# Linear attention and a routed mixture of experts on one core: routing, value projections and the bias rearranged across engines

### What does this kernel compute?

```python
x = L0_attn_x                                  # 16 x 256 tokens of 128 numbers
xn = layernorm(x)
# attention: 16 heads of 8, 32 features a head
q, k, v = split(xn @ w_qkv)
q_prime = exp(z_q - max(z_q)); z_q = q @ proj  # and k_prime likewise
kv = einsum('bhtf,bhtd->bhfd', k_prime, v); k_sum = sum(k_prime, over t)
out = (q_prime @ kv) / (q_prime . k_sum + 1e-6)
attention = out @ w_out + b_out
# routing: 8 experts, three Sinkhorn iterations, the two best
scores = (xn @ router_w.T + router_b) / max(temperature, 0.1)
gates = sinkhorn(scores)                       # rows and columns normalised in turn, 3 times
topk_vals, topk_idx = top_k(gates, 2); topk_gates = topk_vals / (sum + 1e-8)
# experts
all_out[e] = (relu(xn @ wg[e]) * (xn @ wp[e])) @ wo[e]
ffn = xn + sum over the two of all_out * topk_gates
result = x + attention + ffn
```

### Which lines change?

It has several parts, of which the short name tells only some.

1. The features' matmuls on PE become three fp32r products each (rounded part and rest of both operands) in the place of one fp32 product. POOL splits xnT into `xnT_high` and `xnT_low`, DVE splits the weights.
2. The values of all batches are computed during routing (`values`, eight groups of four tiles on PE, `copy_values` on ACT), into `v_aug`, which holds a place for every tile and held xnT before. The loop and SP's staging copies are gone; the steps are written out.
3. `EARLY` is 14, so one more batch is done ahead of the experts and one less after them; the scatter is tied to the features at five a batch.
4. POOL normalises two tiles of each group in the place of DVE, adds the bias to whole groups (128x512), six of them during routing and two between the two rounds of the scatter, and sums the gates. Between returns it does a memset of one column.
5. DVE's part of the routing is shorter: the gates aren't normalised before the choice (the order of the experts doesn't depend on it), the counts aren't copied, and counts are multiplied in fp32r.
6. Fillers on PE at the start are 8 and then two a group in the place of 24 and then one; feature weights come first; before the experts there are 10 more; the first experts' weights are split before the last early step.
7. At the end POOL and DVE each add two planes to four of the eight groups (`combine`), DVE between the last steps of the attention, and ACT stores DVE's groups.

The diff, cut to its core:

```diff
-    EARLY = 13
+    EARLY = 14
-    PER_BATCH = 6
-    LEAD = 6
+    PER_TWO = 10
+    LEAD = 1
...
+        def store_group(engine, g, added, before):
+            engine.wait_ge(added, TOPK * (before + 1))
+            cols = slice(g * GROUP * D, (g + 1) * GROUP * D)
+            engine.dma_start(out[:, cols], acc[:, g * GROUP:(g + 1) * GROUP, :].rearrange("p j d -> p (j d)"))\
+                .then_inc(out_stored, 16)
+
+        def combine(engine, k, g, added, before):
+            engine.wait_ge(plane_landed[k][g], 16)
+            if k == 1:
+                engine.wait_ge(added, TOPK * before + 1)
+            tiles = acc[:, g * GROUP:(g + 1) * GROUP, :].rearrange("p j d -> p (j d)")
+            engine.tensor_tensor(tiles, y_plane(k, g), tiles, ALU.add).then_inc(added, 1)
...
+            for g in range(NG):
+                cols = slice(g * GROUP * P, (g + 1) * GROUP * P)
+                pool.wait_ge(xnT_copied, g + 1)
+                pool.tensor_copy(by_token_tile(xnT_high[:, cols]), xnT_group(g)).then_inc(xnT_rounded, 1)
+                pool.wait_ge(xnT_rounded, g + 1)
+                pool.tensor_tensor(by_token_tile(xnT_low[:, cols]), xnT_group(g), by_token_tile(xnT_high[:, cols].bitcast(F32)),
+                                   ALU.subtract)\
+                    .then_inc(xnT_split, 1)
...
-                pool.tensor_tensor(acc[:, j, cols], acc[:, j, cols], b_out_sb[:, cols], ALU.add).then_inc(bias_added, 1)
+            def add_bias(g):
+                tiles = acc[:, g * GROUP:(g + 1) * GROUP, :]
+                pool.tensor_tensor(tiles, tiles, over_tiles(b_out_sb, GROUP), ALU.add).then_inc(bias_added, 1)
...
+            for g in range(NG - 2):
+                set_ones(g)
+                add_bias(g)
+            pool.wait_ge(gates_exped, 1)
...
-                    pool.wait_ge(z_shifted, 4 * LOOP_FROM - LEAD + 4 * n // PER_BATCH)
+                    pool.wait_ge(z_shifted, 4 * LOOP_FROM - LEAD + 8 * n // PER_TWO)
...
-                    for piece in range(n * NT // SLOT_TILES, (n + 1) * NT // SLOT_TILES):
-                        add_bias(piece)
+                    pool.memset(gap[:, 2 * k + t:2 * k + t + 1], 0.0)
...
-            keep_warm(24, 4)
+            keep_warm(8, 4)
...
-                pe.matmul(bank[Z_BANK + n][:, :], xT(f, par, n % 2), w_feat[:, n // 2, :],
-                          start=True, stop=True).then_inc(z_ready, 1)
+                pe.matmul(to, xT(xnT_high, f, half), w_feat_high[:, qk, :], start=True, stop=False)
+                pe.matmul(to, xT(xnT_high, f, half), w_feat_low[:, qk, :], start=False, stop=False)
+                pe.matmul(to, xT(xnT_low, f, half), w_feat_high[:, qk, :], start=False, stop=True).then_inc(z_ready, 1)
+
+            def values(g):
+                if g == 0:
+                    pe.wait_ge(weights_landed, 16 * N_WEIGHTS)
+                if g >= 2:
+                    pe.wait_ge(v_copied, g - 1)
+                for t in range(GROUP):
+                    mm = pe.matmul(v_bank(g)[:, t * P:(t + 1) * P], xnT(g * GROUP + t), wv_sb[:, :], start=True, stop=True)
                 mm.then_inc(v_ready, 1)
...
                 elif part == 2:
+                    values(2 * (n // 5))
                     pe.wait_ge(row_normed, n // 5 + 1)
...
-                if front:
-                    v(f, f_par)
                 if back:
+                    if route:
+                        values(NG - 2)
+                        values(NG - 1)
                     kv(b, par)
...
+            keep_warm(6, 4)
             rows_T(0, 0, 0)
             rows_T(1, 0, 1)
+            keep_warm(4, 4)
             up(0, 0, 0)
...
             def share():
 
-                settle(dve.tensor_tensor(top_sum[:, :], top[0][:, :], top[1][:, :], ALU.add))
-                settle(dve.tensor_scalar(top_sum[:, :], top_sum[:, :], GATE_EPS, None, ALU.add))
+                dve.wait_ge(gates_summed, 4)
+                settle(dve.reciprocal(gate_inv[:, :], gate_sum[:, :]))
+                for k in range(TOPK):
+                    settle(dve.tensor_tensor(top[k][:, :], top[k][:, :], gate_inv[:, :], ALU.mult))
...
+            for b in range(EARLY, NB):
+                step(b, b // 2, b % 2, front=b + 1 < NB)
+            combine_group(0)
+            denominators(NB - 1)
+            invert(NB - 1)
+            divide(NB - 1)
+            combine_group(1)
+            combine_group(2)
+            add_projection(NB - 1)
+            combine_group(3)
```

More of the change, by code:

```diff
@@ L834, in step @@
                     links(5, 6, 7)
+                if back and route:
+                    copy_values(NG - 2)
+                    copy_values(NG - 1)
                 if back:
@@ L1080, in place @@
[L1080 to L1083 removed]
+                totals = by_expert(bank[ROUTE_BANK][:, W:2 * W])
```

374 lines of the change are left out of this document (191 added, 183 removed).

### What did one profiled run look like?

How to read it: one execution, slowest core, us unless ns; L and a number is a source line. 1 busy time by engine, 2 the same in 40 slices (tenths; PEclk the granted TensorE clock), 3 DMA queues, 4 the chain that set the end, 5 groups by cost and what they waited for, 6 DMA issues and landing times.

```text
span 331.3 us, 6734 instructions
## 1 busy us (share of the span) xinstructions
PE 289.8 (87%) x1988; PEld 248.3 (75%) x1988; DVE 249.8 (75%) x619; ACT 141.8 (43%) x297; POOL 203.3 (61%) x303
## 2 busy tenths in 40 slices
PE   4996858899999999999996999999999999999300
PEld 4894336677777777887776999999999999779200
DVE  4866788856787777777775899999999997772283
ACT  3494432033444455554543555555555554452000
POOL 4000000188888788888500388888888888888391
PEclk9999585659999999999996999999999999999755
DMA  7974000011211111219220488888878871111793
GB/s 239 349 259 147 1 2 16 1 53 61 71 60 69 51 69 60 69 61 309 81 67 0 118 250 237 250 244 258 253 240 248 253 208 49 40 48 49 221 406 134
DMA packets 33749, 46.43 MB, mean 140 GB/s; under 512 B 5472, under 2 KB 22368, under 8 KB 33728
## 3 DMA queue, kind: packets, MB, share of 16 engines
q1 hardware_dynamic: 28608, 36.19, 35.6%
q0 software_dynamic: 4544, 9.84, 8.4%
q10 hardware_dynamic: 576, 0.15, 0.2%
HBM read 27.17 MB, written 17.68 MB: 135 GB/s over the span
## 4 chain that ended last, share of the span: by engine, by line
PE 70%; DVE 10%; POOL 7%; DMA 5%; issue 3%; ACT 1%; SPq 1%; DVEq 0%; POOLq 0%
PE bank L533 14%; PE bank L704 10%; PE bank L554 6%; PE bank L578 6%; PE bank L692 5%; PE bank L693 5%; PE bank L694 5%; POOL rows_y L457 4%; PE bank L568 3%; PE bank L487 3%; DMA x_tile<-slots_x 3%; PE bank L677 3%; PE bank L504 2%; PE bank L540 2%; DVE acc L987 2%
## 5 line engine op out<-in xcount | busy, mean ns | idle before, releaser
L449 POOL DMA_INDIRECT slots_x<-xn,slot_i x64 | 63.3, 989 | 70.8 <-DVE slot_i L1088 60.0
L457 POOL DMA_INDIRECT rows_y<-xn,row_i x78 | 80.6, 1034 | 38.6 <-DVE xn L1175 25.4
L776 ACT ACTIVATE feat<-z_sb 128x512 f32<-128x512 f32 x64 | 39.9, 631 | 72.2 <-DVE z_sb L943 72.1
L936 DVE TENSOR_REDUCE neg_max<-bank 128x16 f32<-128x512 f32 x64 | 43.8, 686 | 28.4 <-PE bank L533 28.4
L692 PE MATMUL bank<-xT_high,w_high 128*128 128x256 f32 x156 | 48.2, 309 | 1.2 <-DVE w_low L1183 1.2
L693 PE MATMUL bank<-xT_low,w_high 128*128 128x256 f32 x156 | 45.0, 288 | 0.0
L694 PE MATMUL bank<-xT_high,w_low 128*128 128x256 f32 x156 | 44.7, 286 | 0.0
L943 DVE TENSOR_TENSOR z_sb<-bank,neg_max 128x512 f32<-128x512 f32 x64 | 42.5, 682 | 1.4
L704 PE MATMUL bank<-w_tile,hidden 128*128 128x128 f32 x312 | 41.3, 275 | 0.0
L533 PE MATMUL bank<-w_feat,xT_stage 128*128 128x512 f32 x80 | 40.1, 603 | 0.0
L704 PEld LDWEIGHTS bank<-w_tile,hidden 128*128 128x128 f32 x312 | 38.2, 192 | 0.1
(11 more groups left out here) (140 smaller groups left out, 489.2 us busy)
## 6 DMA issues: line engine op xcount, KB each, us to landing
w_tile<-w_expert_dram SPq DMA_DIRECT2D x39, 384.0 KB, 3.7
slots_x<-zeros SPq DMA_DIRECT2D x39, 144.0 KB, 2.3
x_tile<-slots_x SPq DMA_DIRECT2D x39, 130.0 KB, 3.3
acc<-x_dram SPq DMA_DIRECT2D x8, 256.0 KB, 5.5
xn<-rows_y SPq DMA_DIRECT2D x8, 256.0 KB, 5.6
w_tile<-rows_y SPq DMA_DIRECT2D x8, 256.0 KB, 5.8
out_dram<-acc SPq DMA_DIRECT2D x8, 256.0 KB, 3.4
xT_stage<-xnT SPq DMA_DIRECT2D x10, 128.0 KB, 2.0
```

Of the source, the lines that this page charges most:

```text
L449: pool.indirect_dma_start(slots_x, bass.IndirectOffsetOnAxis(slot_i[k][:, i:i + 1], 0), xn[:, j, :], None).then_inc(scattered[n % FLIGHT], 16)
L457: pool.indirect_dma_start(rows_y, bass.IndirectOffsetOnAxis(row_i[:, k, t:t + 1], 0), y_tile(k, t), None)\
L776: act.activation(feat[par][n][:, :], z_sb[n][:, :], ACT.Exp).then_inc(feat_ready, 1)
L936: dve.tensor_reduce(neg_max[n][:, :], args(n), AX_X, ALU.max, negate=True).then_inc(z_negmax, 1)
```

### How fast was the old version?

| what | value |
|---|---|
| median of 3 runs | 333.81 us (331.07 to 334.24) |
| the profiled execution, its own time | 333.39 us |
| its span in the trace | 331.3 us |
| busy: PE, DVE, POOL, ACT | 289.8, 249.8, 203.3, 141.8 us |
| moved by DMA | 46.43 MB |
| mean granted clock of TensorE, of full speed | 0.911 |

### What happened to the run time?

New time over old: 0.909, so faster.

The changed kernel takes 303.35 us (median of 6 runs, 301.34 to 305.35), the kernel before 333.6 on the same chip: a ratio of 0.909, with an interval of 0.904 to 0.914. The prediction said 303.5. The profiled execution took 304.25, its span is 302.3.

The account below looks back on a forecast made before the run. PE was taken to bind the early batches and experts, then POOL's returns; the terms put the planes' load at 277.1, plus 24.0 gives a span of 301.1, plus 2.1 and 0.4 gives 303.6, say 303.5; range 292 to 316.

Parts of the forecast that it names:

- A batch of PE: Full early batches on PE: 8.95 us falls to 7.83 through fp32r products, with a 0.16 wait for DVE's division.
- First full batch at a low clock: The first full batch, partly at 1.2 GHz: 11.0 us in place of 12.52, so -1.5.
- Start: Before the scores: fewer fillers and reordered products on PE give -3.0 us, bounds -5 and +1.
- The Sinkhorn part: Sinkhorn part of the routing: shorter features on PE less the added values give -1.5 us, between -3 and +2.
- rival 1: Routing: POOL, slowed beside DVE, has the gates' sums 7 late, all behind moves by 6; time 309.5, chance 0.20.
- Up to the experts: Early batches: -3.4 us with one batch more; last kv to first expert product 8.9 instead of 10.1, so -1.2.
- Experts: The experts on PE: 102.7 us becomes 100.5, since ten fillers before them are priced at -2.2.
- The returns: POOL's 78 returns: without the 64 bias pieces, 14.1 us less from first return to the planes' load.
- Rival 2: The returns don't get denser because the indirect DMA queue, not POOL, paces them; time 315.2 or 317.5, chance 0.12.
- The end: From the first plane load to the end: 24.0 us kept, bounds 20 and 27.
- Rival 3: Early batches: PE stays at 1.2 GHz, each batch costs 7.4 more; time about 392 with all 12, chance 0.02.
- Rival 4: The parts gain but only wait for the scatter and the planes; time stays within 1%, chance 0.02.

Follow-up runs that it names:

- e4_fp32_z: Changed kernel with each feature product as one fp32 matmul in place of three fp32r ones, rest terms left out: 312.25 us, ratio 0.940 to the kernel before.
- e7_weights_in_gaps: Changed kernel with the first two experts' weights split behind kv's masking and behind the division in the last early step, not both ahead of it: 302.29 us.
- e12_scatter_faster: Changed kernel with first weights split in DVE's gaps, four biases moved to POOL's wait at the end, scatters let go 11 to two batches: 298.88 us.
- e2_bias_pieces: Changed kernel with the bias back as 64 pieces between the returns, out of the routing, and without the memsets: 320.3 us, ratio 0.964 to the kernel before.
- e1_no_gap: Changed kernel without the one-column memset between returns, nothing in its place: 303.75 us.

### Why was the prediction right, and where it was not?

**A batch of PE: right.** 7.84 for 7.83, and e4_fp32_z confirms that PE binds; z2 and z3 save 0.33 for the 0.38. One detail was wrong: I forecast 1.34 for z0 and z1 and a wait of 0.16 behind them. A product takes three pitches of 0.23 and a bit, two products 1.47 (155.35 to 156.82 in e7_weights_in_gaps), and no wait shows; that the sum comes out the same is luck, since the products' 1.47 lies near the 1.50 of the division that was to set the time.

**First full batch at a low clock: right in size.** 10.87 for 11.0, granted clock 0.73 from 62.09 to 72.79, as in the earlier trace rows.

**Start: right.** Scores at 24.75 for 25.2 (the terms given add up to -2.8, not -3.0). The fit is in part luck: in the eleven other profiles with this start the scores come at 24.31 to 26.89, 26.40 in the second one of the changed kernel.

**The Sinkhorn part: the failed step.** From the scores to the gates the forecast is 20.60 - 0.4 - 1.5 = 18.7 (-0.4 for the instruction that goes at the scores, and "I take -1.5"). That was 0.4 short for PE and DVE alone: without the bias it measures 19.06. What I left out is the price of POOL's work for DVE, put at nothing. It made 22.77, 4.1 over the forecast, and the first scatter 3.3 late; in the second profile of the same kernel 20.71, 2.0 over, and 2.7 late, since there the splits held nothing. The forecast had the mechanism in rival 1 but looked at it from one side: POOL slowed by DVE, the gates' sums late. The sums were ready at 49.66, some 1.2 to 2.2 later than forecast, but DVE came for them only at 53.52 and did not wait. POOL's eight splits took 15.6 for the forecast 17.6 (the cast 0.61 for 0.85). The 769 ns of the Trainium skill, GPSIMD Engine Reference, section 3.1, for 512 elements are also above the measured 0.61. The remark "most DVE work there reads PSUM" was the right test; the few instructions that don't should have been listed and priced, at up to the length of one POOL pass each.

**Up to the experts: right but for the moved weights.** "with the weights already split: 8.9" priced an edit at nothing: the two subtractions and their wait for ACT stood ahead of the division. That cost 2.0 in the step and, by PE's return at half clock, 1.9 behind it. With the 3.0 that the routing and the start bring these make the 6.9. In e12_scatter_faster, with neither, it is 9.1 from the last kv to the first product.

**Experts: right.** 100.5 for 100.5.

**The returns: right in kind, one term missing.** 64 pieces were priced at 14.1, and e2_bias_pieces leaves 14.4 for them. Besides, the returns got shorter: 78 x (1.034 - 0.965) = 5.4, since only the first stands still behind DVE's subtraction for more than 0.15. Rival 2 (the queue paces the returns) is refuted by 1.27 without, 1.51 with a piece.

**The end: right.** 23.8 for 24.0, with the same count of additions; the forecast did not see that the new split between the engines makes them alternate.

**What binds.** "Still 11 behind the experts, so POOL still binds" became 6.2 behind (272.35 to 278.54), because of the shorter returns, and toward the end they wait for the experts' rows. Rival 3 (PE at 1.2 GHz through the batches) did not come: the granted clock is 1.00 from 72 to 150. Rival 4 had no part in it.

**The total: luck in part.** The profiled span is 1.2 over the forecast's 301.1, as +6.9, -5.5 and -0.2 add up; the median is 0.9 under the profiled run's time, where the forecast had put it 0.4 above. The same kernel measured again has 303.97.

### What carries over to other kernels?

When work is put on an engine that was idle, list the instructions of the others that will run beside it and share its memory interface, and price each of them at the wait for a whole pass of the new work; the new engine's own slack says nothing about that. And since such meetings differ from run to run, compare more than one profile before a part is given its price: here the same kernel had 22.77 and 20.71 for one stretch. When a wait on one chain is removed, ask for the next one at once (here: division, then row loads, then the pace of the scatter), since two edits gained 0.9 to 1.7 us when made alone, which is within the noise, and with a third the three together 4.5 to 5. And a total that fits is not yet an explanation: here +6.9 and -5.5 stand behind a forecast that was off by 0.15.

### What did the runs show of the hardware that was not expected?

DVE, with two SBUF operands beside a POOL pass over SBUF, is held until that pass ends and finishes 0.27 to 0.29 behind it (five cases: 26.86, 36.70, 43.37, and 26.68 behind a one-input cast ending 26.39; `is_best` at 47.97 ends 48.71, behind a `gate_half` of POOL that ends at 48.44). With one operand in PSUM it isn't (40.05, 0.42). The other way round, POOL's indirect DMA instruction stands still when it starts inside such a DVE instruction, and ends 0.83 to 0.87 after it (1.36 for 0.96); one that started 0.26 ahead of it (238.72, changed kernel) keeps its 0.96, and the DVE instruction its 0.69. Equal passes on both take turns, 1.67 for two of 512 columns.

With the returns' period close to that of DVE's loop (2.53 and 2.54) there were 1 and 2 returns over 1.1 in the two profiles of the changed kernel and 5 in that of e1_no_gap; with a period longer by a fifth 12 of 78. That the period is the reason is argued from the places where the returns start, and was not tried apart.
